# Delta through one softplus instruction, the powers in other PSUM banks, and new instruction orders between the two mixtures of experts

### Which function is being tuned?

```python
def _L1_attn_ref(resid, ...):        # 256 channels (e), 16 states (n)
    x = rmsnorm(resid) * norm_w
    skip = x @ skip_w.T
    x = silu(conv(x @ in_w.T) + conv_b)
    A = -jnp.exp(A_log)
    delta = jax.nn.softplus(x @ Wd1.T @ Wd2_w.T + Wd2_b)
    Bm, Cm = x @ WB.T, x @ WC.T
    def step(h, inp):
        x_l, d_l, B_l, C_l = inp
        A_bar = jnp.exp(d_l[:, :, None] * A)
        h = A_bar * h + (d_l * x_l)[:, :, None] * B_l[:, None, :]
        return (h, jnp.einsum('ben,bn->be', h, C_l))
    ...
    y = (ys + x * W_D) * silu(skip)
    return resid + y @ out_w.T
```

### Which lines change?

Delta of both groups is written by one ScalarE instruction for each half, `Softplus` with the bias, from PSUM straight into `mdl`. ScalarE's absolute value, exponential, `1 +`, positive part and logarithm go, and so do VectorE's steps 8, 10 and 11 and most of step 9, with their buffers and waits. The banks of the powers for n in 0, 3, 6, 9 become those of the output sum (`S_SUM`), so the first `add` waits for the last such power to be used. As buffers that shared memory with the mixture's are gone, some waits for the mixture's end go. The lists are new from the end of the first mixture to the start of the second, and a little beyond: two powers stand ahead of the second group's normalization on ScalarE, the suffix sums ahead of the first mixture's last statistics on VectorE, and four weight splits ahead of and among GpSimd's products. `table(...)` loads ScalarE's table when its name differs from the last one.

```diff
-EXP_LN, SILU = "natural_log_exp_and_others", "silu_and_others"
+EXP_LN, SILU, SOFTPLUS = "natural_log_exp_and_others", "silu_and_others", "softplus"
...
     'act': [
...
-        ('sprep', 1, 2), ('power', 0), ('power', 1), ('power', 2), ('power', 3), ('split', 1, 0), ('power', 4),
-        ('power', 5), ('sprep', 1, 4), ('power', 6), ('power', 7), ('power', 8), ('sprep', 1, 7), ('sprep', 1, 6),
-        ('power', 9), ('power', 10), ('power', 11), ('power', 12), ('power', 13), ('sprep', 1, 8), ('power', 14),
-        ('sprep', 1, 9), ('power', 15), ('C', 1), ('B', 0), ('decay', 0), ('B', 1), ('B', 2), ('decay', 1),
-        ('split', 1, 1), ('B', 3), ('split', 1, 2), ('split', 1, 3), ('split', 1, 4), ('decay', 2), ('B', 4),
-        ('decay', 3), ('B', 5), ('decay', 4), ('B', 6), ('decay', 5), ('B', 7), ('decay', 6), ('C', 4), ('decay', 7),
-        ('B', 8), ('split', 1, 5), ('split', 1, 6), ('C', 7), ('B', 9), ('decay', 8), ('B', 10), ('decay', 9),
-        ('B', 11), ('B', 12), ('decay', 10), ('decay', 11), ('B', 13), ('C', 10), ('decay', 12), ('residual',),
-        ('B', 14), ('split', 1, 7), ('C', 13), ('decay', 13), ('B', 15), ('decay', 14), ('decay', 15), ('skip',),
...
         ('silu', 1, 1, 1), ('silu', 1, 1, 2), ('silu', 1, 1, 3), ('weights', 1, 1), ('silu', 1, 1, 4),
-        ('const', 1), ('sum', 0, 0), ('silu', 0, 1, 0), ('weights', 0, 1), ('silu', 0, 1, 1), ('moe_result', 0, 0),
-        ('silu', 0, 1, 2), ('silu', 0, 1, 3), ('silu', 0, 1, 4), ('silu', 0, 1, 5), ('sprep', 0, 0), ('sprep', 0, 2),
-        ('sprep', 0, 3), ('silu', 0, 1, 6), ('sprep', 0, 4), ('sprep', 0, 6), ('sprep', 0, 7), ('silu', 0, 1, 7),
-        ('silu', 0, 1, 8), ('sprep', 0, 8), ('sum', 0, 1), ('sprep', 0, 9), ('moe_result', 0, 1), ('sprep', 1, 0),
-        ('sprep', 1, 2), ('power', 0), ('power', 1), ('power', 2), ('power', 3), ('split', 1, 0), ('power', 4),
-        ('power', 5), ('sprep', 1, 4), ('power', 6), ('power', 7), ('power', 8), ('sprep', 1, 7), ('sprep', 1, 6),
-        ('power', 9), ('power', 10), ('power', 11), ('power', 12), ('power', 13), ('sprep', 1, 8), ('power', 14),
-        ('sprep', 1, 9), ('power', 15), ('C', 1), ('B', 0), ('decay', 0), ('B', 1), ('B', 2), ('decay', 1),
...
+        ('silu', 0, 0, 8), ('const', 1), ('sum', 0, 0), ('silu', 0, 1, 0), ('weights', 0, 1), ('silu', 0, 1, 1),
+        ('moe_result', 0, 0), ('silu', 0, 1, 2), ('silu', 0, 1, 3), ('sprep', 0, 0), ('silu', 0, 1, 4),
+        ('silu', 0, 1, 5), ('sprep', 0, 2), ('sprep', 0, 3), ('silu', 0, 1, 6), ('silu', 0, 1, 7), ('silu', 0, 1, 8),
+        ('sprep', 0, 4), ('sprep', 0, 6), ('sprep', 0, 7), ('sprep', 0, 8), ('sum', 0, 1), ('moe_result', 0, 1),
+        ('power', 0), ('power', 1), ('split', 1, 0), ('sprep', 1, 0), ('split', 1, 1), ('sprep', 1, 2),
+        ('split', 1, 2), ('power', 2), ('power', 3), ('power', 4), ('power', 5), ('split', 1, 3), ('sprep', 1, 4),
+        ('power', 6), ('power', 7), ('power', 8), ('power', 9), ('power', 10), ('power', 11), ('sprep', 1, 7),
+        ('sprep', 1, 6), ('power', 12), ('power', 13), ('sprep', 1, 8), ('power', 14), ('power', 15), ('decay', 0),
...
     'dve': [
...
-        ('sprep', 0, 6), ('product', 0, 1, 7), ('weigh', 0, 1, 7), ('product', 0, 1, 8), ('sprep', 0, 8),
-        ('sprep', 0, 9), ('end', 1, 1, 0), ('sprep', 0, 10), ('end', 1, 1, 1), ('sprep', 0, 11), ('suffix',),
...
+        ('sprep', 0, 3), ('weigh', 0, 1, 6), ('product', 0, 1, 7), ('product', 0, 1, 8), ('weigh', 0, 1, 7),
+        ('sprep', 0, 6), ('suffix',), ('end', 1, 1, 0), ('sprep', 0, 9), ('end', 1, 1, 1), ('weigh_row', 0),
...
     'pool': [
...
-        ('deviation', 1, 0, 0), ('scales', 0), ('sprep', 1, 1), ('deviation', 1, 1, 0), ('scales', 1), ('residual',),
-        ('weigh_power', 1), ('weigh_power', 2), ('weigh_power', 4), ('weigh_power', 5), ('weigh_power', 7),
-        ('weigh_power', 8), ('weigh_power', 10), ('weigh_power', 11), ('weigh_power', 12), ('weigh_power', 13),
...
+        ('taps',), ('deviation', 1, 0, 0), ('scales', 0), ('sprep', 1, 1), ('deviation', 1, 1, 0), ('scales', 1),
+        ('residual',), ('split', 1, 0), ('split', 1, 1), ('weigh_power', 1), ('weigh_power', 2), ('weigh_power', 4),
+        ('weigh_power', 5), ('split', 1, 2), ('split', 1, 3), ('weigh_power', 7), ('weigh_power', 8),
+        ('weigh_power', 10), ('weigh_power', 11), ('weigh_power', 12), ('weigh_power', 13), ('weigh_power', 14),
...
         S_PREP, S_B, S_C, S_SUM = ((2, 0), (3, 5)), (0, 2), (1, 4), (6, 7)
-        S_SKIP, S_DEC, S_POWER = S_B, S_PREP[1], S_C
+        S_SKIP, S_DEC, S_POWER = S_B, S_PREP[1], S_SUM
 
         LOADS = (range(0, 1), range(1, GT), range(GT, TILES))
...
                 pool.wait_ge(MAM["delta_x_ready"], 2)
-                if j == 0:
-                    pool.wait_ge(F[0]["block_added"], GROUPS * BLK0)
                 pool.wait_ge(MAM["power_ready"], 2 * n + 2)
                 if due(n - 2):
                     pool.wait_ge(MAM["half_gathered"], 2 * (n - 2))
...
                     act.wait_ge(MAM["dbc_ready"], g + 1)
                     act.activation(mparts[:, g, :], bank(S_PREP[g][0]), ACT.Copy).then_inc(MAM["bc_copied"], 1)
                 if part == 8:
-                    table(EXP_LN)
-                    if due(g):
-                        act.wait_ge(MAM["rounded_ready"], 2)
-                        act.wait_ge(MAM["exp_added"], 2)
+                    table(SOFTPLUS)
                     for h in range(2):
                         act.wait_ge(MAM["d2_ready"], 2 * g + h + 1)
-                        act.activation(mab[:, h, :], bank(S_PREP[g][1 - h]), ACT.Abs, bias=bd2[:, h:h + 1])\
-                           .then_inc(MAM["abs_ready"], 1)
-                        act.wait_ge(MAM["abs_ready"], 2 * g + h + 1)
-                        act.activation(mab[:, h, :], mab[:, h, :], ACT.Exp, scale=-1.0).then_inc(MAM["exp_ready"], 1)
-                    if g == 1:
-                        act.wait_ge(F[0]["weighted_ready"], GROUPS * PAIRS)
-                        for h in range(2):
-                            act.wait_ge(MAM["exp_ready"], 2 * g + h + 1)
-                            act.activation(bank(S_SUM[h]), mab[:, h, :], ACT.Identity, bias=one[:, 0:1])\
-                               .then_inc(MAM["plus_ready"], 1)
-                        for h in range(2):
-                            act.activation(bank(S_PREP[g][1 - h]), bank(S_PREP[g][1 - h]), ACT.Relu, bias=bd2[:, h:h + 1])\
-                               .then_inc(MAM["relu_ready"], 1)
-                if part == 9:
-                    table(EXP_LN)
-                    for h in range(2):
-                        act.wait_ge(MAM["exp_ready"], 2 * g + h + 1)
-                        if g == 1:
-                            act.wait_ge(MAM["rounded_ready"], 2 * g + h + 1)
-                        act.activation(mlog[:, h, :] if g == 0 else bank(S_SUM[h]), mab[:, h, :], ACT.Ln, bias=one[:, 0:1])\
-                           .then_inc(MAM["log_ready"], 1)
+                        act.activation(mdl[:, g, h, :], bank(S_PREP[g][1 - h]), ACT.Softplus, bias=bd2[:, h:h + 1])\
+                           .then_inc(MAM["delta_ready"], 1)
 
...
                     act.wait_ge(MAM["suffix_ready"], h + 1)
                     if n in SUMMED:
                         if n == SUMMED[0]:
-                            act.wait_ge(F[0]["product_ready"], GROUPS * BLK0)
+                            act.wait_ge(F[0]["weighted_ready"], GROUPS * PAIRS)
+                            act.wait_ge(F[0]["yT_copied"], GROUPS)
                         else:
                             act.wait_ge(MAM["half_gathered"], 2 * SUMMED[SUMMED.index(n) - 1] + 2)
                         power_to = bank(S_POWER[h])
                     else:
                         j = PRODUCTS.index(n)
-                        if j < DECAYS:
-                            act.wait_ge(F[0]["block_added"], GROUPS * BLK0)
                         if due(j - DECAYS + 1):
                             act.wait_ge(MAM["powers_weighed"], j - DECAYS + 1)
                         power_to = mpow[:, j % DECAYS, h, :]
...
                                       ALU.subtract).then_inc(MAM["bc_part_ready"], 1)
-                if part == 8:
-                    if due(g):
-                        dve.wait_ge(MAM["delta_ready"], 2 * g)
-                    for h in range(2):
-                        dve.wait_ge(MAM["abs_ready"], 2 * g + h + 1)
-                        dve.tensor_scalar(mxb[:, h, :], bank(S_PREP[g][1 - h]), bd2[:, h:h + 1], 0.0, ALU.add, ALU.max)\
-                           .then_inc(MAM["d2_copied"], 1)
                 if part == 9:
-
-
-                    for h in range(2):
-                        dve.wait_ge(MAM["exp_ready"], 2 * g + h + 1)
-                        if g == 0:
-                            dve.tensor_scalar(mw[:, h, :], mab[:, h, :], 1.0, 1.0, ALU.add, ALU.subtract)\
-                               .then_inc(MAM["rounded_ready"], 1)
```

(67 more changed lines are left out.)

115 lines of the change are left out of this document (52 added, 63 removed), and 19 rows, old and new, of the table ORDER.

### What did one profiled run look like?

How to read it: one execution, slowest core, us unless ns; L and a number is a source line. 1 busy time by engine, 2 the same in 40 slices (tenths; PEclk the granted TensorE clock), 3 DMA queues, 4 the chain that set the end, 5 groups by cost and what they waited for, 6 DMA issues and landing times.

```text
span 284.3 us, 3328 instructions; the slowest of 8 cores (273.0 to 284.3 us)
## 1 busy us (share of the span) xinstructions
PE 251.1 (88%) x834; PEld 142.6 (50%) x834; DVE 215.1 (76%) x474; ACT 170.3 (60%) x360; POOL 169.1 (60%) x163
## 2 busy tenths in 40 slices
PE   7899889999999996975635998999999999999991
PEld 2356448655665442422112344444556756677860
DVE  4588888978878589598898999999773664553644
ACT  2556765549754753999975677596213714476642
POOL 4479582215110026669969999999741006678972
PEclk9999999999999999985555688888888888888886
DMA  4880000000000044000000000000000002122101
GB/s 88 231 217 25 0 1 0 0 3 0 0 1 2 0 103 147 2 0 0 0 1 1 0 0 0 0 0 0 2 1 0 1 6 94 70 82 83 30 0 38
DMA packets 6473, 8.75 MB, mean 31 GB/s; under 512 B 2163, under 2 KB 5043, under 8 KB 6454
## 3 DMA queue, kind: packets, MB, share of 16 engines
q1 hardware_dynamic: 6454, 8.53, 10.9%
HBM read 8.27 MB, written 0.26 MB: 30 GB/s over the span
## 4 chain that ended last, share of the span: by engine, by line
PE 41%; ACT 11%; DVE 8%; issue 5%; POOL 3%; POOLq 0%; ACTq 0%; DVEq 0%
PE PS L1741 8%; PE PS L1632 5%; DVE mh L1416 5%; PE PS L1547 4%; PE PS L1551 4%; PE PS L1548 4%; ACT mpow L994 4%; PE PS L1471 3%; PE PS L1731 2%; ACT L736 2%; PE PS L1609 2%; PE PS L1630 1%; POOL mdB L672 1%; ACT PS L994 1%; PE PS L1627 1%
## 5 line engine op out<-in xcount | busy, mean ns | idle before, releaser
L1731 PE MATMUL PS<-mparts,pickr 128*128 128x512 f32 x48 | 28.6, 667 | 16.8 <-DVE mdB L1388 12.1
L865 ACT ACTIVATE silu<-PS 128x512 f32<-128x512 f32 x40 | 23.6, 596 | 28.3 <-PE PS L1551 28.2
L1291 DVE TENSOR_TENSOR hidden<-PS,silu 128x512 f32<-128x512 f32 x40 | 27.3, 686 | 16.8 <-PE PS L1551 7.5
L1547 PE MATMUL PS<-z,wsplit 128*128 128x512 f32 x80 | 39.4, 492 | 0.4 <-ACT silu L865 0.3
L1416 DVE TENSOR_TENSOR_SCAN mh<-PS,entry,mdB 128x512 f32<-128x512 f32 x32 | 38.4, 1261 | 1.2 <-POOL mdB L684 1.2
L684 POOL TENSOR_TENSOR mdB<-mdx,ys 128x1024 f32<-128x1024 f32 x16 | 37.4, 2363 | 2.0 <-DVE mdx L1367 1.4
L1300 DVE TENSOR_TENSOR hidden<-PS,hidden 128x512 f32<-128x512 f32 x38 | 25.8, 688 | 13.7 <-PE PS L1609 13.4
L1551 PE MATMUL PS<-z,wsplit 128*128 128x512 f32 x80 | 33.3, 416 | 0.0
L1548 PE MATMUL PS<-z,wsplit 128*128 128x512 f32 x80 | 33.3, 416 | 0.0
L1741 PE MATMUL PS<-mP,ident 128*128 128x512 f32 x60 | 33.1, 703 | 0.0
L672 POOL TENSOR_TENSOR mdB<-mpow,mdx 128x1024 f32<-128x1024 f32 x12 | 28.0, 2363 | 6.1 <-ACT mpow L994 5.9
(11 more groups left out here) (203 smaller groups left out, 524.0 us busy)
## 6 DMA issues: line engine op xcount, KB each, us to landing
raw<-in_wm SPq DMA_DIRECT2D x10, 576.0 KB, 6.5
wtaps<-in_taps_wide SPq DMA_DIRECT2D x1, 512.0 KB, 4.9
X<-in_x SPq DMA_DIRECT2D x1, 256.0 KB, 6.6
out_x<-X SPq DMA_DIRECT2D x2, 128.0 KB, 1.9
X<-in_x SPq DMA_DIRECT2D x1, 192.0 KB, 4.0
wqkv<-in_wqkv SPq DMA_DIRECT2D x1, 192.0 KB, 4.3
raw<-in_wm SPq DMA_DIRECT2D x1, 192.0 KB, 2.4
wskip<-in_wskip SPq DMA_DIRECT2D x1, 128.0 KB, 5.5
```

Of the source, the lines that this page charges most:

```text
L1291: dve.tensor_tensor(buf["hidden"][:, kk % HIDDEN, :], bank(M_UP[kk % 2]), buf["silu"][:, kk % 2, :], ALU.mult)\
L1547: mm(dst, w[0], x[:, 0], start=start, stop=False)
L1731: return mm(bank(k), pickr[:, j:j + 1].to_broadcast([P, P]), mparts[:, g, :], start=True, stop=True)
```

### How fast was the old version?

| | |
|---|---|
| the three runs | 279.42, 285.85, 279.29 us |
| profiled execution, slowest core (core 3) | span 284.3 us (the eight cores 273.0 to 284.3) |
| busy, share of the span | PE 88%, DVE 76%, ACT 60%, POOL 60% |
| granted TensorE clock of that core, mean | 0.853 (the two cores shown fastest: 0.935 and 0.930) |
| from 111.10 to 151.40 us: busy of 40.30 us | PE 25.61, DVE 32.99, ACT 35.59, POOL 32.67; clock 0.67 |
| from 151.40 to 172.70 us: busy of 21.30 us | PE 17.05, DVE 21.24, ACT 14.94, POOL 20.71; clock 0.68 |
| from 172.70 to 207.80 us: busy of 35.10 us | PE 34.67, DVE 32.05, ACT 20.57, POOL 31.31; clock 0.81 |
| POOL, power times delta x (L672) | 12 instructions, 28.0 us, 2363 ns of one |
| ACT, a power (L994) | 32 instructions, about 0.7 us of one |
| ACT, logarithm of the second group (L964) | 2 instructions, 1.29 us, from 142.60 us |
| ACT, idle before the second group's normalization (L894, 110.71 us) | 5.10 us |
| copy of the first mixture's output sum (ACT, L872) | 101.45 us; its statistics on DVE (L1094) from 102.87 us |

### Faster or slower?

Change in run time: -1.3%.

The changed kernel took 274.89 us (median of four runs, 274.51 to 276.25), the kernel before 279.37 us; the ratio is 0.987, with a 95% interval of 0.982 to 0.992 (0.984 by these two medians alone). The forecast was 276.9 us. In thirteen comparable runs made with the experiments the kernel before took 276.58 to 279.52 us, median 277.81, so 279.4 us lies at the upper end of its spread. In some runs a die's granted clock stays low to the end of the kernel: those runs are left out, and of those cores only the time up to 151 us is used (core 3 before is one; its first scan input comes 47.6 us behind the copy of the first mixture's sum, where two cores with a full clock have 47.4). Timelines of the kernel before and after are of core 3; the page after is of core 1.

What follows compares the result with a forecast made beforehand. GpSimd and ScalarE were taken to alternate as the bound from 111 to 151 us, then VectorE to 172 us and TensorE to the end; 2.1 us plus 0.4 us gave 279.4 - 2.5 = 276.9 us, range 274.2 to 279.3 us.

Steps and rivals of the forecast that it cites:

- The 2.5 us: Whole forecast gain: first scan input 2.1 us earlier plus 0.4 us for the scan's new orders, taken off 279.4 us.
- The products start at 115.7 us, 0.7 us earlier: GpSimd's power products between the mixtures: start at 115.7 us instead of 116.41, with two splits of 0.7 us ahead.
- a delay of 0.7 us of the first mixture's end: End of first mixture: suffix sums and the softplus before ScalarE's output-sum copy may delay this chain by about 0.7 us.
- Two powers made early are worth 2.5 us of ScalarE's time: ScalarE between the mixtures: two powers made before the normalization gain another 2.5 us.
- ScalarE's second delta takes 4.0 us, not 6.2: ScalarE between the mixtures: two softplus and two table loads make 4.0 us instead of 6.2, a gain of 2.2 us.
- The products take 31.2 us and the scan starts at their end, as delta is ready long before: GpSimd's products: 28.3 us work, 1.5 us splits, 1.4 us wait; end and first scan input 146.9 us, old 1.40 us wait gone.
- The new orders in the scan give 0.4 us, and the gain is carried through: Scan and after: new orders add 0.4 us; VectorE scans without a gap to 172 us, so the gain reaches the end.
- TensorE is full from 172 us to the end: After the scan, from 172 us: TensorE is full to the end, so the 2.5 us gain is carried through.

### Why the forecast held in its range and was 2 us too high

The main cause of the measured gain is that the earlier delta lets GpSimd start the first group's power products in time that was lost before. Softplus writes delta at once, so the sums over later deltas run before the first mixture's last statistics (at 100.0 us, 11.2 us earlier). Two things follow. The first two powers run ahead of the second group's normalization, where ScalarE was idle for 5.10 us, and GpSimd no longer waits 2.88 us for the first of them; and its small operations on the scales end 10.0 us instead of 12.1 us behind the copy of the first mixture's sum. Less the two weight splits now ahead of them (1.41 us), GpSimd's products start 3.6 us earlier in the stretch that begins with that copy. Two runs show that it takes both, softplus and the new place of the powers: softplus put alone into the old orders made no difference (277.1 to 280.2 us, ratio 1.003, interval 0.999 to 1.007; the stretch from the copy to the second mixture's last down product 166.7 us, against 166.1 to 167.1 before), and the early powers with the old formula made it longer (282.37 and 282.91 us, stretch 169.6 to 171.3 us). The two together, with every other order and bank as before, gave 275.37 to 276.81 us and a stretch of 163.8 us on six of eight cores, and the full change 162.8 us on its best cores.

The forecast was closer at the scan's first input (146.9 us, measured 146.66 us on core 3) than its steps were, and that was luck: the products started 3.1 us earlier than forecast, and the way from there to the scan took 34.1 us instead of 31.2. Most of the 2 us by which the time was missed is not in the steps either. The 2.5 us were taken off 279.4 us, while the kernel before had a median of 277.81 us in thirteen other runs; against that the changed kernel is 2.9 us faster.

- *The products start at 115.7 us, 0.7 us earlier.* This step failed, and it is the one that was mis-sized: on the same core they started at 112.56 us, 3.9 us earlier. I had added two splits and a delay of 0.7 us of the first mixture's end. The splits cost their 1.41 us. The delay did not come: the copy of the sum started at 101.23 us, not 101.45, and the suffix sums ended before the statistics could start. And GpSimd's small operations on the scales, from 108.62 to 113.53 us before, took 3.0 us, not 4.9. In the timelines VectorE no longer works beside them on two operands in SBUF; with one such pair of instructions moved back beside them, one power took 1.44 us again instead of 1.01, which shows 0.4 of the 1.9 us.
- *Two powers made early are worth 2.5 us of ScalarE's time.* Right in mechanism. What counts is that GpSimd no longer waits 2.88 us for its first power. With those two powers put back in the changed kernel, the first product started 4.3 us later and the kernel took 281.8 and 283.8 us. On the one core whose clock stayed whole there, the first scan input came 4.3 us later too; on the seven others TensorE's clock fell to 0.50 at the convolution, and it came 5.7 to 7.2 us later.
- *ScalarE's second delta takes 4.0 us, not 6.2.* It took 3.9 us. That gain alone reached nothing: with softplus alone in the old orders the table that it leaves is the wrong one, and 1.28 us to load the exponential stand ahead of the first power.
- *The products take 31.2 us and the scan starts at their end, as delta is ready long before.* Failed. They took 32.2 us, and another 1.90 us passed before the first scan input, waiting for the copy of a row of B, which stands behind VectorE's last gathers. Delta times x of the second group, moved ahead of those gathers, runs beside GpSimd's products and takes 3.48 us, where beside an idle GpSimd it took 1.28 us; the four products around it take 10.24 us instead of 9.3. Between the first product and the first scan input 1.5 of the 3.9 us were lost again: 1.42 us to two splits, 0.6 us to slower products and 0.5 us to the longer wait, less 1.1 us of waits for powers that went. In the kernel with softplus and early powers alone, where delta times x still stands behind the products, the last wait was 1.23 us; but of the 1.4 us by which its products started sooner, with no splits ahead of them, only 0.4 us were left at the scan, so that place of delta times x is not shown to be the better one.
- *The new orders in the scan give 0.4 us, and the gain is carried through.* Half right. Where the clock stayed whole, the scan took 49.3 us from first to last, against 49.6 us with the old scan orders in the same kernel. But on four of the eight cores of the profiled run it took 50.4 to 51.6 us. On core 1, one of the two of 51.6 us, the granted clock was 0.50 (1.2 GHz) from 171.2 to 178.0 us. TensorE had been busy 3.45 of the 6 us up to 172 us there, and 3.25 on a core whose clock stayed whole. These cores set the time: their spans are 271.1 to 272.8 us and those of the undisturbed ones 269.6 to 269.9 us. With the old scan orders the clock fell too, to 0.50 for 3.4 us, on some cores at nearly the same time, and the scan took 49.6 to 49.7 us on all six cores that can be compared.
- *TensorE is full from 172 us to the end.* I took this from the core with a low clock, 34.67 of 35.10 us. On core 0 of the kernel before, with a full clock there, it was busy 27.97 of the 33.00 us from 172 us, and VectorE was the bound (32.55 us). The gain was carried through all the same, but not for that reason.
- *What was not forecast:* the second mixture's new order, 52.3 us from its first block to its last down product where it was 53.2. That is 0.9 us, and it accounts for the difference between the full change and softplus with early powers alone.

### What carries over to other kernels?

Ask of a shorter computation which idle time its result can now be used in, and reorder for that: the shorter delta was worth nothing in the old order, and 2.3 us (166.1 to 163.8 us of the stretch) with the sums and two powers moved. Count table loads by their place: in an engine that was idle anyway 1.28 us delayed nothing, and ahead of the first power they made the first product 1.6 us later. Count what a VectorE instruction with two SBUF inputs costs GpSimd, and the other way round, before you put one beside the other where GpSimd is the bound. And before you explain why one order loses more than its delay, look at TensorE's clock on each core: a normalization that came late brought a fall to 0.50 with it, and 1.4 to 2.9 us more.

### What did the runs show of the hardware that I had not expected?

- A VectorE instruction with two inputs in SBUF and a GpSimd instruction lengthen each other. GpSimd's power over 128x4 took 1.01 us alone or beside VectorE instructions that read PSUM, and 1.33 to 1.80 us beside ones on SBUF alone; moving one pair of such instructions moved the longer time with it (1.36 to 1.01 us where they left, 1.01 to 1.44 us where they came). A pair of 128x512 products took VectorE 1.28 us beside an idle GpSimd and 3.48 us beside its products: the second of them ran from 139.71 to 142.54 us and ended 0.55 us behind the end of GpSimd's product at 141.99 us, and the GpSimd products that it touched took 2.79 and 2.81 us instead of 2.36. The Trainium skill, "SBUF — State Buffer", section "SBUF: two separate sides", says that the two engines hold a port pair as an exclusive lock for a whole instruction, and that a VectorE instruction needs it in a 2-port mode or, against a GpSimd instruction that reads SBUF, with two SBUF inputs; this pair agrees, as it got through only when GpSimd's product had ended.
- A softplus over 128x512 from PSUM took ScalarE 0.69 us, as much as an exponential (0.69 to 0.71 us). A switch to its table and back cost 1.28 us each way. The Trainium skill, "ScalarE activation tables: per-element evaluation and per-set limits", section "What a function is on this engine", puts two functions of different sets one load of 1283 ns apart; the trace agrees, with 1.28 us.
- A lower clock of TensorE in the middle of a stage that VectorE bounds costs nothing or over 1 us, by the order of TensorE's own work: at 0.50 for 3.4 us the scan took 49.6 us with the old scan orders (0.50 from 169.6 to 173.0 us) and 50.4 us with the new ones (from 172.0 to 175.5 us, where a full clock gave 49.3); at 0.50 for 6.8 us it took 51.6 us with the new ones.
- The clock fell on some cores and not on others that ran the same lists in the same run. Eight matmuls of the convolution took 3.70 us at a granted clock of 1.00, 5.40 us where it was 0.50 for 3.4 us, and 6.65 us where it was 0.50 for 6.8 us.
